# LayerNorm variances as short rows, spread over the channels through DRAM

**Profile.** The page is one execution under the profiler, slowest core; times in us unless marked ns, Lnnn a source line. Parts: engine busy times, 40 slices in busy tenths (PEclk is TensorE's granted clock), DMA queues, the critical chain, the costliest instruction groups (busy, mean ns, idle before and its releaser), DMA issues.

```text
span 3080.2 us, 133553 instructions
## 1 busy us (share of the span) xinstructions
PE 2695.5 (88%) x56874; PEld 1872.1 (61%) x56874; DVE 1940.2 (63%) x3440; ACT 2004.8 (65%) x4241; POOL 487.5 (16%) x624
## 2 busy tenths in 40 slices
PE   0089999999999788999999999999999999999986
PEld 0077777777777545665755756646657557466463
DVE  4578888888888724546556456465465564654655
ACT  0077777777777646657667577576576675775764
POOL 4022222222222200011011010010110110100102
PEclk9999999999999999999999999999999999999998
DMA  9822222222222110011010010010110100100001
GB/s 160 155 63 65 64 64 64 65 64 64 64 65 64 44 28 17 9 27 32 3 33 19 16 33 13 23 33 6 30 30 6 34 17 18 33 13 23 22 7 29
DMA packets 146423, 124.80 MB, mean 41 GB/s; under 512 B 106064, under 2 KB 139856, under 8 KB 144336
## 3 DMA queue, kind: packets, MB, share of 16 engines
q1 hardware_dynamic: 137648, 97.95, 14.8%
q0 software_dynamic: 8192, 19.28, 1.9%
q10 hardware_dynamic: 288, 3.24, 0.3%
HBM read 81.86 MB, written 38.54 MB: 39 GB/s over the span
## 4 chain that ended last, share of the span: by engine, by line
PE 39%; ACT 16%; DVE 6%; issue 4%; DVEq 0%; ACTq 0%; POOLq 0%; POOL 0%
PE bank L1003 39%; ACT var_rstd L876 3%; ACT gate_t L895 2%; ACT gate_u L899 2%; ACT gate_t L897 2%; ACT squares L868 2%; ACT gate_u L906 1%; ACT ffn_y L924 1%; DVE ffn_y L1267 1%; ACT mixer_out L916 1%; DVE ffn_hidden L1270 1%; DVE gate_t L1228 1%; ACT mixer_in L975 1%; ACT var_rstd L879 1%; DVE gate_u L1231 1%
## 5 line engine op out<-in xcount | busy, mean ns | idle before, releaser
L843 POOL TENSOR_TENSOR out_chunk<-tokens_tail,ffn_o 128x448 f32<-128x448 f32 x112 | 117.8, 1052 | 1766.8 <-DVE ffn_o L1275 1766.8
L653 DVE TENSOR_REDUCE max<-bank 113x16 f32<-113x784 f32 x256 | 248.3, 970 | 65.1 <-PE bank L567 65.1
L656 DVE TENSOR_TENSOR shifted<-bank,max 113x784 f32<-113x784 f32 x256 | 250.0, 976 | 32.8 <-DVE max L653 0.2
L1003 PE MATMUL bank<-xmid_chunk,weights 64*128 64x448 f32 (+1 forms) x672 | 230.8, 602 | 43.0 <-ACT ffn_o L929 17.3
L1003 PEld LDWEIGHTS bank<-forward_twiddles,dft 128*96 128x96 f32 x1600 | 198.9, 168 | 107.0 <-issue 58.1
L489 ACT ACTIVATE probsT<-bank 113x392 f32<-113x392 f32 x512 | 228.3, 506 | 54.4 <-PE bank L583 54.4
L1226 DVE SCALAR_TENSOR_TENSOR gate_u<-bank,minus_rd,gate_t 96x256 f32<-96x256 f32 (+1 forms) x208 | 97.6, 469 | 253.5 <-ACT gate_u L899 248.0
L1003 PE MATMUL bank<-forward_twiddles,dft 128*96 128x128 f32 x1600 | 220.9, 282 | 22.6 <-DVE gate_t L1228 13.6
L567 PE MATMUL bank<-k,q 64*49 64x98 f32 x8192 | 202.6, 247 | 27.1 <-issue 26.3
L868 ACT ACTIVATE squares<-bank 128x448 f32<-128x448 f32 x224 | 121.4, 542 | 158.6 <-PE bank L1003 158.6
L567 PEld LDWEIGHTS bank<-k,q 64*49 64x49 f32 x8192 | 180.0, 121 | 68.3 <-issue 68.3
(11 more groups left out here) (127 smaller groups left out, 5821.4 us busy)
## 6 DMA issues: line engine op xcount, KB each, us to landing
x_stats_in<-x_dram SPq DMA_DIRECT2D x32, 588.0 KB, 25.4
x_group<-x_dram SPq DMA_DIRECT2D x256, 73.5 KB, 2.6
x_residual<-x_dram SPq DMA_DIRECT2D x256, 73.5 KB, 1.9
x_mid<-x_mid_group POOLq DMA_DIRECT2D x256, 73.5 KB, 2.1
xmid_chunk<-x_mid SPq DMA_DIRECT2D x224, 84.0 KB, 2.1
out_dram<-out_chunk SPq DMA_DIRECT2D x224, 84.0 KB, 1.9
forward_twiddles<-twiddles_dram ACTq DMA_DIRECT2D x1, 1600.0 KB, 6.7
inverse_twiddles<-twiddles_dram ACTq DMA_DIRECT2D x1, 1568.0 KB, 10.7
```

The lines of the kernel that those rows point to most:

```text
L653: nc.vector.tensor_reduce(top, src, AX.X, ALU.max).then_inc(mxs.sem, 1)
L656: nc.vector.tensor_tensor(p[PROW, b, :, :, :, 0:WT].rearrange("p r w s t -> p r (w s) t"), src, top.unsqueeze(3).to_broadcast([64 + WT, 2, ...
L843: nc.gpsimd.tensor_tensor(ob[:, k % 2, :], xb[:, tok], o16[:, k % 2, :], ALU.add)\
L1003: return nc.tensor.matmul(dst, lhs, rhs, start=start, stop=stop)
```

**Old kernel.**

- time, median of 3 (lowest to highest): 3075.95 us (3073.85 to 3077.71)
- the profiled execution's own time: 3082.14 us
- its span: 3080.2 us
- PE busy in the span: 2695.5 us (88%)
- ACT busy: 2004.8 us (65%)
- DVE busy: 1940.2 us (63%)
- share of PE in the chain that ended last: 39%

**Computes.**

```python
x = shortcut + o                                   # attention block
h = gelu(_conv1x1(_bn(x, gamma2, beta2), mlp_w1, mlp_b1))
x = x + _conv1x1(h, mlp_w2, mlp_b2)                # MLP, 48 -> 192 -> 48
t = to_tokens(x)                                   # (32, 3136, 48)
t = t + attn(_ln_t(t), ...)                        # Fourier mixer
t = t + ffn(_ln_t(t), ...)                         # FFN with 5-bit-exponent, 2-bit-mantissa products
def _ln_t(v, eps=1e-05):
    m = mean(v, -1); s = var(v, -1)                # over the 48 channels of a token
    return (v - m) / sqrt(s + eps)
def attn(x, ...):
    h = relu(bn(x @ w1.T))                         # 48 -> 96
    X = fft(h, axis=1, norm='ortho')               # over the 3136 tokens
    xr = relu(X.real * rd - X.imag * idg + rb)
    xi = relu(X.imag * rd + X.real * idg + ib)
    return bn(ifft(xr + 1j * xi, axis=1).real @ w2.T)
```

**Patch.** The averaging matrix of most chunks becomes `avgrow`, 128 x 32 with one useful column for each image: the chunks of a unit (`LN_G`: two or three chunks) write their variances to separate groups of 32 partitions of one bank. One `rstd` works on the whole unit (96 or 64 partitions). SyncE stores each chunk's two rows to a DRAM buffer, waits for them, and reads them back over 48 partitions of each image into `squares_rstd`, which also holds the squares. The last two chunks of LayerNorm A keep the full-width product, one each. Orders of the tiles and bank numbers change with it: the centred chunks take banks 0 to 4 (n % 5), the variances bank 5. For the MLP's and the FFN's tiles the banks (4, 5, 2, 3, 0, 1) replaces (4, 1, 2, 3, 0, 5).

```diff
-LAG = 2
+LN_G = {"F": [(0, 1), (2, 3, 4), (5, 6)], "A": [(0, 1), (2, 3, 4), (5,), (6,)]}
+UNIT_OF = {ln: {n: g for g, chunks in enumerate(units) for n in chunks} for ln, units in LN_G.items()}
+SPREADS = {ln: [sum(len(chunks) > 1 for chunks in units[e::2]) for e in range(2)] for ln, units in LN_G.items()}
+SV = 5
 T_LAST = {n: min(2 * n + 1, NX - 1) for n in range(NT)}
 T_AFTER = {m: [n for n in range(NT) if T_LAST[n] + 3 == m] for m in range(NX)}
 T_LATE = [n for n in range(NT) if T_LAST[n] + 3 >= NX]
-BESIDE_LN = [[("t", n) for n in T_LATE[:1]], [("t", n) for n in T_LATE[1:]]] + [[("z", n)] for n in range(NZ)] + [[]]
...
+P3 = [[("t", 5), ("c", 0), ("c", 1)], [("t", 6), ("c", 2), ("v", 0), ("c", 3)], [("z", 0), ("c", 4), ("v", 1)],
+      [("z", 1)], [("z", 2)], [("z", 3), ("c", 5)], [("z", 4), ("c", 6), ("v", 2)], [("z", 5), ("v", 3)]]
+P3_DVE = [("z", 0), ("z", 1), ("z", 2), ("n", 0), ("n", 1), ("z", 3), ("z", 4), ("n", 2), ("n", 3), ("n", 4), ("z", 5),
+          ("n", 5), ("n", 6)]
...
+    rs_dram = nc.dram_tensor("rstd_bounce", [2, 3, 2, CH], f32, kind="Internal").ap()
...
-            sq = sb("squares", [128, LAG + 1, CH], at=part)
-            ve = sb("var_rstd", [128, 2, CH], at=part)
+            sv = sb("squares_rstd", [128, SV, CH], at=part)
+            rs = sb("rstd_rows", [96, 2, CH], at=part)
...
             def layernorm_tiles(ln, stream):
-                for n in range(NCH + LAG):
-                    if n < NCH:
-                        side.append(("xc" + ln, n, ln_s[ln], n, stream, n % 4))
-                    if n >= LAG:
-                        side.append(("var" + ln, n - LAG, ve_s[ln], n - LAG, stream, 4 + n % 2))
+                for g, chunks in enumerate(LN_G[ln]):
+                    for n in chunks:
+                        side.append(("xc" + ln, n, ln_s[ln], n, stream, n % 5))
+                    side.append(("var" + ln, g, ve_s[ln], g, stream, 5))
+
+            def last_norm(ln, i):
+
+                if ln == "F":
+                    return ("A", i + 1) if i + 1 < PAIRS else ("F", i - 1)
+                return ("F", i - 2) if i > 1 else ("A", i - 1 if i else None)
+
+            def spread_done(ln, i, g):
+
+                lots = {"A": (i, max(i - 1, 0)), "F": (min(i + 2, PAIRS), i)}[ln]
+                return 32 * (lots[0] * SPREADS["A"][g % 2] + lots[1] * SPREADS["F"][g % 2] + g // 2 + 1)
...
+            side += [("fup", j, y16_s, j, "tail", (5, 2, 3)[j]) for j in range(HB)]
...
+            side += [tile + ((4, 5, 2, 3, 0, 1)[n % 6],) for n, tile in enumerate(mlp)]
...
+                def spread(ln, i):
+                    for g, chunks in enumerate(LN_G[ln]):
+                        if len(chunks) > 1:
+                            sp.wait_ge(rs_s[ln].sem, rs_s[ln].done(i, g))
+                            for at in range(len(chunks)):
+                                sp.dma_start(rs_dram[g % 2, at], rs[32 * at:32 * at + 2, g % 2, :]).then_inc(row_s, 16)
+                                stored[0] += 16
+                            sp.wait_ge(row_s, stored[0])
+                            first = chunks[0] % SV
+                            for b in range(2):
+                                sp.dma_start(sv[64 * b:64 * b + C, first:first + len(chunks), :],
+                                             rs_dram[g % 2, 0:len(chunks), b, :].unsqueeze(0)
+                                             .to_broadcast([C, len(chunks), CH])).then_inc(bc_s[g % 2], 16)
+
                 def body(f, m, t):
                     if f is not None:
                         for k in range(XR):
                             load(f, k)
+                    if t is not None:
+                        spread("F", t)
                     for k in range(NCH):
                         if t is not None:
                             store(t, k)
                         if f is not None and k + XR < NCH:
                             load(f, k + XR)
+                    if f is not None:
+                        spread("A", f)
...
                 def square(ln, i, n):
 
                     act.wait_ge(xc_ps[ln].sem, xc_ps[ln].done(i, n))
-                    nc.scalar.activation(sq[:, n % (LAG + 1), :], bank_of["xc" + ln, n][:, 0:CH], ACT.Square)\
-                        .then_inc(sq_s[ln].sem, 1)
-
-                def rstd(ln, i, n):
-
-                    act.wait_ge(vr_ps[ln].sem, vr_ps[ln].done(i, n))
-                    if n >= 2:
-                        act.wait_ge(ln_s[ln].sem, ln_s[ln].done(i, n - 2))
-                    nc.scalar.activation(ve[:, n % 2, :], bank_of["var" + ln, n][:, 0:CH], ACT.Ln, bias=c("lneps"))\
+                    if n >= SV:
+                        act.wait_ge(ln_s[ln].sem, ln_s[ln].done(i, n - SV))
+                    else:
+                        other, rnd = last_norm(ln, i)
+                        if rnd is not None:
+                            act.wait_ge(ln_s[other].sem, ln_s[other].done(rnd))
+                    nc.scalar.activation(sv[:, n % SV, :], bank_of["xc" + ln, n][:, 0:CH], ACT.Square,
+                                         bias=c("padone")).then_inc(sq_s[ln].sem, 1)
+
+                def rstd(ln, i, g):
+
+                    chunks = LN_G[ln][g]
+                    rows = slice(0, 32 * len(chunks)) if len(chunks) > 1 else slice(0, 128)
+                    buf = rs[rows, g % 2, :] if len(chunks) > 1 else sv[:, chunks[0] % SV, :]
+                    act.wait_ge(vr_ps[ln].sem, vr_ps[ln].done(i, g))
+                    if g >= 2 and len(chunks) > 1:
+                        act.wait_ge(bc_s[g % 2], spread_done(ln, i, g - 2))
+                    nc.scalar.activation(buf, bank_of["var" + ln, g][rows, 0:CH], ACT.Ln, bias=c("lneps", rows))\
                         .then_inc(ve_s[ln].sem, 1)
-                    act.wait_ge(ve_s[ln].sem, ve_s[ln].done(i, n))
-                    nc.scalar.activation(ve[:, n % 2, :], ve[:, n % 2, :], ACT.Exp, scale=-0.5)\
-                        .then_inc(rs_s[ln].sem, 1)
+                    act.wait_ge(ve_s[ln].sem, ve_s[ln].done(i, g))
+                    nc.scalar.activation(buf, buf, ACT.Exp, scale=-0.5).then_inc(rs_s[ln].sem, 1)
...
                 def body(f, m, t):
                     if m is not None:
                         gates(m, 0)
-                    for n in range(NCH + LAG):
+                    for n in range(NCH + 1):
                         if t is not None and n < NCH:
                             square("F", t, n)
                         if m is not None and n + 1 < X1:
                             gates(m, n + 1)
-                        if t is not None and n >= LAG:
-                            rstd("F", t, n - LAG)
+                        if t is not None and n in (2, 5, 7):
+                            rstd("F", t, (2, 5, 7).index(n))
...
+                        if f is not None and kind == "c":
                             square("A", f, n)
-                        if m is not None:
-                            for kind, k in BESIDE_LN[n]:
-                                if kind == "t":
-                                    mixer_out(m, k)
-                        if f is not None and n >= LAG:
-                            rstd("A", f, n - LAG)
+                        if f is not None and kind == "v":
+                            rstd("A", f, n)
...
                 def variance(ln, i, n):
-                    pe.wait_ge(sq_s[ln].sem, sq_s[ln].done(i, n))
+                    pe.wait_ge(sq_s[ln].sem, sq_s[ln].done(i, LN_G[ln][n][-1]))
                     free("var" + ln, n)
-                    mm(bank_of["var" + ln, n][:, 0:CH], c("avg"), sq[:, n % (LAG + 1), :]).then_inc(vr_ps[ln].sem, 1)
+                    for at, k in enumerate(LN_G[ln][n]):
+                        ins = mm(bank_of["var" + ln, n][32 * at:32 * at + 32, 0:CH], c("avgrow"), sv[:, k % SV, :]) \
+                            if len(LN_G[ln][n]) > 1 else \
+                            mm(bank_of["var" + ln, n][:, 0:CH], c("avg"), sv[:, k % SV, :])
+                    ins.then_inc(vr_ps[ln].sem, 1)
...
+                        if t is not None and n in (2, 5, 7):
+                            variance("F", t, (2, 5, 7).index(n))
...
+                    for kind, n in [tile for tiles in P3 for tile in tiles]:
+                        if m is not None and kind in "tz":
+                            (mixer_out if kind == "t" else idft2)(m, n)
+                        if f is not None and kind == "c":
                             centre("A", f, n, x1_s, xa)
-                        if f is not None and n >= LAG:
-                            variance("A", f, n - LAG)
+                        if f is not None and kind == "v":
+                            variance("A", f, n)
...
                 def layernorm(which, i, n):
-                    dve.wait_ge(rs_s[which].sem, rs_s[which].done(i, n))
-                    src, r = bank_of["xc" + which, n][:, 0:CH], ve[:, n % 2, :]
```

(69 more changed lines are left out.)

**After the run.** New time over old: 1.070, so slower.

| | before | after |
|---|---|---|
| time, median (lowest to highest), us | 3076.83 (3073.85 to 3079.54) | 3290.53 (3279.39 to 3309.76) |
| ratio to before, 95% interval | | 1.070 (1.064 to 1.076) |
| profiled execution's own time / span, us | 3082.14 / 3080.2 | 3281.25 / 3279.6 |
| PE busy, us (share) | 2695.5 (88%) | 2720.9 (83%) |
| ACT busy, us | 2004.8 | 1915.9 |

The changed kernel is 7.0% slower, 214 us. ScalarE was busy for 89 us less. TensorE was given less to do as well: the products of the squares took 196 us before and 110 us after, in the third stage. But it was busy for 25 us longer, and its share of the span fell.

A forecast was written before the change was run, and what follows sets the result against it. TensorE was taken to bound the third stage (busy 105.0 of 113 us); +1 to +2 us a round over 15 rounds plus about 10 for the first and last gave near +27 us, 3103 us, range 3040 to 3160 in 8 of 10 cases.

The forecast's parts named there:

- a full-width variance takes 0.85 us: TensorE's variance products: LayerNorm F costs 3 x 1.0 instead of 7 x 0.85 us, LayerNorm A 3.7 instead of 5.95.
- a store and a read are 2.1 us each: Each unit's rows wait for both DMAs; with the two functions and the multiplication the latency is 6 to 7 us.
- the MLP starts 5 to 6 us later in a round: After LayerNorm F: late second-unit variances and banks freed late by layernorms delay the MLP's start 5 to 6 us a round.
- ScalarE's relief gives back 1 us a round: ScalarE loses seven pairs of 0.63 and 0.58 us, 8.5 us a round; about 1 us offsets the MLP's later start.
- LayerNorm A keeps 3 us of gain: In LayerNorm A seven other products cover the latency, so 3 us of gain are kept there.
- The 113 us window: Third stage: the length taken for a round, of which TensorE is busy for 105.0 us.
- 1 to 2 us in 15 rounds: Third stage: the net loss a round, +1 to +2 us, counted over 15 rounds.
- 10 us for the first and last: First and last rounds of the third stage, with nothing beside the latency, add about 10 us.
- The rival: Latency hides behind the gates, which ScalarE finishes sooner; half of the 80 us stays, 3035 us; faster given 0.28.

**Why the prediction had the direction right and the size wrong.**

The kernel was forecast at 3103 us, 27 us slower, in a range up to 3160; it took 3290.53 us, 214 us slower.

**The main cause.** In LayerNorm F, TensorE now waits three times a round, 4.0, 3.9 and 2.9 us, for banks that VectorE's layernorms have yet to read, where the longest such wait before was 0.5 us, and behind the waits it works at half its clock. In the round shown that stretch grew from 24.7 to 38.4 us, and the round from 121.0 to 136.4 us. Undoing the change in LayerNorm F alone brought the time to 3098.0 us, 30 us over the kernel before in the same set of runs; undoing it in LayerNorm A alone left 3255.0 us, 187 us over. Two things make the waits. One is the round trip of the reciprocal deviations through DRAM: with the store and the read back left out (the kernel then multiplies by the squares, so this is no way to a usable kernel) it took 3142.0 us, 149 us less. The other is the place of four layernorms in VectorE's program: with only these moved ahead of gates the kernel took 3208.5 us, 82 us less. With both the time was 3017.8 us, 1.8% below the kernel before (ratio 0.979 to 0.984), with the new banks and products still in place. Neither of the two alone explains the loss.

**That a full-width variance takes 0.85 us and a unit (the two or three chunks whose variances share a bank) 0.95 to 1.0.** Right at full clock, and a little cautious: two 128x32 products took 0.88 us to the next one's start (2068.99 to 2069.87), and three took 0.88 us as well (2093.65 to 2094.53, in the kernel without the round trip and with the layernorms moved). The products of the squares fell from 196 to 110 us, 86 us less. With the round trip left out and the four layernorms moved the kernel was 54 us faster than before, so some of the gain reaches the time, but not in LayerNorm F: its stretch was 25.5 us even then, against 24.7 us before, with TensorE busy for 20.1 us of it. The Trainium skill, page "TensorE: Matmul & The Clock Gate", section "Part 3: Packing small matmuls", gives a measured speedup of 2.38 for three column tiles. Three full variances one after another would be 2.55 us by the 0.85 us, against 0.88, so this trace agrees that the tiles run at the same time, and shows a larger factor, 2.9.

**That a store and a read are 2.1 us each, by the chunk's load.** Two errors of opposite sign: the store took 1.2 us, but the read 3.0 us for two chunks and 4.1 for three (4.37 us in the round shown). For two chunks they cancel. For the second unit, of three chunks, store and read took 5.6 us instead of 4.2, and SyncE's issuing of the DMAs, which the sum left out, about 1 us. From the end of `rstd` (the two functions) to the layernorm it was 6.6 us, and with the functions and the multiplication 8.5 us (2085.7 to 2094.2), against 6 to 7 us forecast. A chunk's load of 84 KB was taken as the measure for reads of 168 and 252 KB. How much of the difference is size is not settled, as the chunk's own load went from 2.1 to 3.1 us too.

**That the MLP starts 5 to 6 us later in a round.** This is the term that failed: it was 13.7 us in the round shown, and 13.6 us on average over the fourteen full rounds, which lost 13.7 us each as a whole. Of three waits the prediction had the second and the third. The first, 4.0 us at the sixth centring, was left out: the second unit was said to come late because of this centring, but that the centring itself waits, for the bank of chunk 0, was not counted. Here it was VectorE's order that set its length. The first unit's read was issued at 2074.1 us and such reads take 3.0 us, while VectorE was held by the gates of x tile 5 until 2079.7 us; with the round trip left out, the wait was still 4.00 us. The layernorm stands behind gates whose own inputs come late, and TensorE's next product stands behind the layernorm. The round trip lies hidden behind that: with the layernorms moved it was 1.98 us with the round trip and 0.51 us without.

**That only durations have to be added.** The sum had no term for the clock. After the waits the granted clock was 0.51 (1.2 GHz, the lower of the two levels) for 5.2 us from 2080.4 and for 11.9 us from 2094.3, and a centring took 1.83 us instead of 1.02. With the three waits filled by eleven products whose results are overwritten, the clock was 0.980 instead of 0.939 and the time 3220.7 us: about 70 of the 214 us are the clock's. This is why TensorE was busy for 25 us longer with 86 us of work taken away: in the filled kernel it was busy for 2768.3 us, which without the 170 added products at 0.79 us each would be an estimated 2634 us, 62 us less than before. The Trainium skill, page "TensorE: Matmul & The Clock Gate", section "Part 1: The HAM clock gate", says that a monitor of how busy TensorE has been gates its clock, and names two states, 1.2 and 2.4 GHz. The trace agrees: 0.51 in both stretches behind the waits and 1.00 in the stretch of LayerNorm F before.

**That ScalarE's relief gives back 1 us a round.** No run shows it in the changed kernel: in LayerNorm F's stretch ScalarE was busy for 24.5 of 38.4 us, no longer near full, as it had itself to wait for TensorE. Of its expected 8.5 us a round (136 us in 16 rounds; its busy time fell by 89) part was never there: the square now takes its bias from a column of the constants and lasts 632 ns, not 542, 14 times a round, 1.3 us. The Trainium skill, page "ScalarE: Activation LUTs", section "What ACT_TABLE_LOAD costs", gives about 93 ns for each such per-partition operand; the trace's 90 ns agree.

**That LayerNorm A keeps 3 us of gain.** It lost 1.2 us (22.7 to 23.9). TensorE had 1.8 us less to do there, but the last inverse-transform copy stands on VectorE behind three layernorms that wait for the read, and TensorE waited 2.2 us for it in that stretch (0.2 before). Without the round trip this wait was 0.5 us at the longest. With the change in LayerNorm A alone the kernel was 30 us slower than before.

**The round and the sum.** The 113 us window that the prediction calls a round is shorter than one; a round is 121.0 us. This did little to the sum, which counted products and waits. Its own terms, 1 to 2 us in 15 rounds and 10 us for the first and last, give 25 to 40 us, and 27 lies at the low end. There are fourteen full rounds, and they lost 13.7 us each on average (121.4 to 135.1 us), 192 us; the rest of the third stage lost 25 us where 10 were put.

**The rival**, that the latency hides behind the gates and 3035 us come out, failed in both its parts. The first unit's latency did hide behind the gates, but they then held the layernorm longer than the latency would have; and the second unit's, 6.6 us, stood bare as the second wait. What stays open: how the 149 us of the round trip divide between the latency, the traffic of its DMAs and the clock behind the waits, as no run had the waits filled and the round trip left out at once, or the traffic kept without the waiting.

**What to carry to other kernels.**

When work is moved off an engine in exchange for latency, write down each engine's program order around the new wait and ask for each consumer what stands in front of it: here a layernorm with its data at hand waited for unrelated gates, and TensorE waited for the layernorm. Waits of 3 to 4 us on TensorE cost their length and a half-speed stretch behind them here, so price both. Take the price of a DMA from one of the same size and in a chain, and where a wait can't be avoided, see whether its consumer can be put ahead of work that waits for something else.

**What the runs showed of the hardware.**

Three products on separate groups of 32 columns, of 448 columns of data each in float32, took as long as two, 0.88 us to the next product, and about as long as one full-width product (0.84 us). Products that nobody needed made the kernel faster: with four, four and three of them in the waits it took 3220.7 us instead of 3290.5, at a granted clock of 0.980 instead of 0.939. The stores of three chunks' rows, two rows of 1792 bytes each, landed in 1.2 us, while the read that spread them over 48 partitions of each image took 4.4 us.
